# Two graph-attention layers on one core: the adjacency matrix transposed by VectorE instead of by DMA, with the nodes in another order

## The chip, the core and the metric

The kernel runs on one core of a Trainium2 chip. The core has a matrix engine (TensorE, in the profile PE, with its weight loads apart as PEld), a vector engine (VectorE, DVE), an activation engine (ScalarE, ACT), a general engine (GpSimd, POOL), a queue processor (SyncE, SP) and 16 DMA engines that all queues share. The metric is the device time of one execution in microseconds. A change of less than about 2% counts as none here.

## The reference

There are 8192 nodes with 128 features and a dense 0/1 adjacency matrix of 8192 x 8192 int32 (268 MB). Each layer is a pre-norm residual block, `x = x + GAT(relu(layernorm(x)))`:

```
layer 0 (2 heads of 64):  e = leaky_relu(s1[i] + s2[j], 0.2);  att = softmax_j(where(adj[i,j] == 1, e, -9e15));  out_i = sum_j att[i,j] * W3h[j]
layer 1 (8 heads of 16):  scores = leaky_relu(s_src[i] + s_dst[j] + a_b, 0.2);  masked by adj, softmax over j;  elu(sum_j attn * h_j + h)
```

The kernel never forms the 8192 x 8192 scores. exp(leaky_relu(s1+s2)) is a product of a function of i and a function of j, one pair of functions where s1+s2 is positive and another pair where it is negative. So a 0/1 mask "adjacent and negative" and a mask "adjacent and positive" (layer 0), or "adjacent" and "adjacent and negative" (layer 1), are multiplied on TensorE with tables that depend on j alone, and the factors of i are put on afterwards.

## The kernel before

**Stages.** Prologue 0 (layernorm, projections, tables), layer 0, prologue 1, layer 1, and a closing stage (elu and residual). Between stages every engine waits for all the others (`phase_over`).

**Tables.** In a prologue DVE copies the projections out of PSUM (L454); then for each of 32 groups of two node blocks POOL multiplies them with the exponentials (`pro_pool`, L389 twice and L391), ACT rounds the product to bf16 (L524), DVE subtracts (L444), ACT rounds again (L527), and DVE subtracts again (L448). Three bf16 parts stand for one f32 table.

**Layer 0** walks 16 chunks of 512 rows i. In each chunk there are 16 groups k of 4 blocks of 128 columns j. For each group ACT writes six 128x512 signs (`side0`, L669) and DVE two (`compare0`, L723) into an 8-bit mask; DVE ANDs it with the adjacency (`keep_minus0`, L740), makes the other mask with XOR (`make_plus0`, L745), and TensorE multiplies 64 mask blocks of 128x128, as weights, with 195 columns of the table (L789). Four mask buffers (`SLOTS`) go round; DVE and ACT make groups 0 and 1 of the next chunk before they copy the sums of this one out (`copy_out0`, L687). TensorE's loop is a hardware loop of one chunk a turn (L778). ACT's and DVE's are hardware loops of two chunks a turn (`pair_loops0`, L691), with the last two chunks behind them.

**The adjacency** must lie with j on the partitions. A piece is 512 rows i by 2048 columns j, four pieces a chunk. POOL issues two casting DMAs a piece (int32 to 8 bit, `load0`, L658) into `nat`, SP four DMA transposes (L805) from `nat` into `adjT`, and SP one store of `adjT` to `adjT8` in DRAM (L810), which layer 1 reads. A DMA transpose moves two-byte elements, so two 8-bit columns stay side by side: a mask's innermost pair (`PAIR` = 2) holds two blocks j, and a weight load reads with a step of 2 bytes. `nat` and `adjT` have two buffers each. Between these DMAs POOL also normalises the sums of the chunk before (`norm`, L862 to L877), one of four steps behind each of the loads of pieces 1, 2 and 3 (two behind the last): the load of piece 2 is issued behind the first step, which waits for the sums of the finished chunk.

**Layer 1** walks 4 ranges of 2048 rows, 8 heads and 16 groups: DVE (L957) and ACT (L939) compare, DVE ANDs (L970), TensorE multiplies (L1061, L1068), SP loads `adjT8` (L1081).

Of the kernel before, what the change touches and what calls it, by code (L numbers as in the profile page):

```python
# [33 lines left out]
PAIR = 2  # L34
# [13 lines left out]
def gat_kernel(nc, x, adj, W1, b1, W2, b2, W3, W3T, b3, a, Ww, WwT, Wb, aw, ab, ident_in, out):  # L48
# [14 lines left out]
    with ctx:  # L63
# [13 lines left out]
        adjT8 = scratch("adjT8", [NCH, P, NB // PAIR, CH * PAIR], u8)  # L77
# [72 lines left out]
        nat = [r.take(bf16, IB, JP0 * P // PAIR) for _ in range(S0)]  # L150
        adjT = [r.take(bf16, JP0 // PAIR, CH) for _ in range(S0)]
        mminus = [r.take(fp8, H0, GJ0 // PAIR, CH, PAIR) for _ in range(SLOTS)]
        mplus = [r.take(fp8, H0, GJ0 // PAIR, CH, PAIR) for _ in range(SLOTS)]
# [4 lines left out]
        adj8 = [r.take(fp8, WIDE, GJ1 // PAIR, CH, PAIR) for _ in range(SLOTS)]  # L158
        mask8 = [r.take(fp8, WIDE, GJ1 // PAIR, CH, PAIR) for _ in range(SLOTS)]
# [47 lines left out]
        xv = x.rearrange("(b p t) d -> p b (t d)", p=P, t=PAIR)  # L207

        def paired(tile):
            return tile.rearrange("p (b t) d -> p b (t d)", t=PAIR)  # L210

        def half_slice(a, b):
            return slice(a // PAIR, b // PAIR)
# [121 lines left out]

        def pro_sync(p):
            for g in range(LG):
                if p.l == 1 and g == LG - 1:
                    sync.wait_ge(x1_last, 16)
                rows = x_all[:, g * LB:(g + 1) * LB, :]  # L340
                if p.l == 0:
                    sync.dma_start(paired(rows), xv[:, half_slice(g * LB, (g + 1) * LB), :]).then_inc(p.x_in[g], 16)
                else:
                    sync.dma_start(rows, x1_dram[:, g * LB:(g + 1) * LB, :]).then_inc(p.x_in[g], 16)
# [9 lines left out]
            sync.dma_start(s1_rows[p.l], rows_sb[p.H:2 * p.H, :]).then_inc(p.s["rows_stored"], 16)  # L354
            sync.wait_ge(p.s["rows_stored"], 16)
# [3 lines left out]
        def pro_pool(p):  # L359
# [32 lines left out]

        def pro_dve(p):
# [80 lines left out]
        def pro_act(p):  # L474
            H, HD, K = p.H, p.HD, p.K
            if p.l == 0:
                load_weights(act, 0)

# [50 lines left out]
            act.wait_ge(p.s["rows_stored"], 16)  # L529
# [56 lines left out]
        def norm_last():  # L586
# [29 lines left out]
            dve.wait_ge(x_chunk_in, 16 * NCH)  # L616
# [180 lines left out]
        def main0_sync():  # L797
# [15 lines left out]
            for q in range(NP0):  # L813
                piece(0, q, True)
                if q >= 1:
                    store(0, q - 1)
# [502 lines left out]
```

## Time and profile before

| | us |
|---|---|
| median of 3 runs | 4238.77 (4227.17 to 4380.54) |
| the profiled execution | 4234.09 |
| its span in the profile | 4232.4 |
| prologue 0, to the first matmul of layer 0 | 0 to 178.6 |
| layer 0 | 178.6 to 1667.1 |
| prologue 1 | 1667.1 to 1820.2 |
| layer 1 | 1820.2 to 4174.7 |
| closing stage | 4174.7 to 4232.4 |

In the profile a row of the timeline gives the start, the duration, the engine, the line, output and input, and how many instructions were merged; behind it in brackets stands the idle time before it and what ended it. A row of the groups gives the busy time in all, the mean in ns of one, and the idle time before with its causes.

### The profile page before, as it was taken

To read this page: it belongs to the slowest core of one execution; us is meant where nothing else is said; L and a number is where in the kernel's file an instruction comes from. 1 tells how busy PE (TensorE), PEld (TensorE's weight loads), DVE (VectorE), ACT (ScalarE), POOL (GpSimd) and SP (SyncE) were. 2 spreads that over 40 slices of the span, in tenths; PEclk is the share of its full clock that TensorE was granted. 3 is DMA by queue.
4 is the path that set the end of the run, shared out by engine and by line. 5 is a ranking of instruction groups with operands and counts; after the bars stand their busy time and mean duration, and the time that the engine had idled before them with its cause. 6 is when DMAs were issued, how large, how long until landed. Compare 5 with 4: busy or idle time off the path is not lost.

```text
span 4232.4 us, 128357 instructions
## 1 busy us (share of the span) xinstructions
PE 3790.2 (90%) x53730; PEld 3369.2 (80%) x53730; DVE 3553.4 (84%) x3055; ACT 3443.6 (81%) x3105; POOL 1304.8 (31%) x1322
## 2 busy tenths in 40 slices
PE   4399999999999997469999999999899999999994
PEld 3399999999999997357878778787788887787883
DVE  7566565666666566889999999999999999999998
ACT  4466666666666664589999999999899999999994
POOL 6334334444434343612121211212121221212120
PEclk8699999999999998789999999999999999999997
DMA  1699998899999885257777777777677777777776
GB/s 45 85 146 155 143 160 147 138 142 156 156 143 145 149 146 123 77 178 245 248 253 248 243 242 253 247 248 254 220 258 247 254 246 234 250 248 252 247 244 225
DMA packets 613400, 829.57 MB, mean 196 GB/s; under 512 B 285166, under 2 KB 294128, under 8 KB 600112
## 3 DMA queue, kind: packets, MB, share of 16 engines
q1 hardware_dynamic: 569528, 733.56, 57.2%
q0 software_dynamic: 37728, 78.39, 17.4%
q10 hardware_dynamic: 5538, 8.85, 0.9%
q8 instruction: 464, 7.60, 0.7%
q14 instruction: 142, 1.16, 0.1%
HBM read 871.76 MB, written 83.17 MB: 226 GB/s over the span
## 4 chain that ended last, share of the span: by engine, by line
PE 73%; DVE 13%; issue 6%; ACT 3%; DMA 2%; POOL 2%; SPq 1%; POOLq 1%; DVEq 0%; ACTq 0%
PE bank L789 31%; PE bank L1068 28%; PE bank L1061 12%; DVE work L970 4%; DVE work L957 3%; ACT work L939 2%; POOL work L389 1%; SPq L805 1%; DVE work L444 1%; PE bank L578 1%; POOLq L204 1%; DVE Xt L448 1%; DMA work<-in_adj 1%; DMA work<-adjT 1%; DVE work L986 1%
## 5 line engine op out<-in xcount | busy, mean ns | idle before, releaser
L939 ACT ACTIVATE work<-work,s_all 128x2048 int8<-128x2048 f32 x1216 | 2304.2, 1994 | 41.4 <-PE bank L1068 35.6
L1068 PEld LDWEIGHTS bank<-Xt,work 128*128 128x128 fp8e4 x32768 | 1533.5, 97 | 198.1 <-issue 131.1
L1068 PE MATMUL bank<-Xt,work 128*128 128x102 bf16 x32768 | 1571.2, 208 | 87.3 <-DVE work L970 83.6
L789 PE MATMUL bank<-Xt,work 128*128 128x195 bf16 x16384 | 1436.0, 249 | 119.5 <-DVE work L745 70.4
L789 PEld LDWEIGHTS bank<-Xt,work 128*128 128x128 fp8e4 x16384 | 1424.6, 98 | 130.9 <-issue 123.8
L669 ACT ACTIVATE work<-work,s_all 128x512 int8<-128x512 f32 x1536 | 967.5, 713 | 423.5 <-PE bank L789 377.0
L970 DVE TENSOR_TENSOR work<-work 128x2048 int32<-128x2048 int32 x512 | 1210.9, 2365 | 6.2 <-ACT work L939 6.2
L957 DVE TENSOR_SCALAR work<-work,s_all 128x2048 fp8e4<-128x2048 f32 x832 | 1076.0, 1324 | 9.5 <-DMA work<-s_rows 5.0
L1061 PE MATMUL bank<-Xt,work 128*128 128x408 bf16 x4096 | 831.0, 344 | 50.7 <-PEq L1045 36.8
L740 DVE TENSOR_TENSOR work<-work 128x1024 int32<-128x1024 int32 x256 | 339.1, 1324 | 499.5 <-DMA work<-work 261.0
L1061 PEld LDWEIGHTS bank<-Xt,work 128*128 128x128 fp8e4 x4096 | 367.7, 96 | 317.4 <-issue 55.5
L1133 POOL TENSOR_TENSOR x_in<-x_in,Ai 128x272 f32<-128x272 f32 x32 | 48.7, 1522 | 1801.4 <-DVE work L986 1801.4
L745 DVE TENSOR_TENSOR work<-work 128x1024 int32<-128x1024 int32 x256 | 326.9, 1277 | 0.1
L723 DVE TENSOR_SCALAR work<-work,s_all 128x512 fp8e4<-128x512 f32 x512 | 272.5, 574 | 54.3 <-PE bank L789 27.8
L862 POOL TENSOR_TENSOR work<-work,Ai 128x390 f32<-128x390 f32 x60 | 51.9, 865 | 490.7 <-ACT work L687 487.4
L658 POOL DMA_DIRECT2D work<-in_adj x128 | 94.4, 740 | 247.4 <-DMA work<-work 175.8
L389 POOL TENSOR_TENSOR work<-work 128x256 f32<-128x256 f32 x128 | 109.0, 871 | 62.4 <-ACT work L514 42.3
L687 ACT COPY work<-bank 128x390 f32<-128x390 f32 x64 | 26.3, 498 | 107.3 <-PE bank L789 107.3
L578 PE MATMUL bank<-wcat,work 128*128 128x132 f32 (+1 forms) x256 | 44.2, 348 | 65.7 <-DVE work L454 65.6
L578 PEld LDWEIGHTS bank<-wcat,work 128*128 128x128 f32 x256 | 42.9, 253 | 66.9 <-DVE work L454 66.9
L1135 POOL TENSOR_TENSOR work<-work,Ai 128x272 f32<-128x272 f32 x32 | 84.9, 2653 | 0.0
L864 POOL TENSOR_TENSOR w<-work 128x390 f32<-128x390 f32 x60 | 73.6, 1226 | 10.7 <-POOL work L863 10.7
(109 smaller groups left out, 1578.7 us busy)
## 6 DMA issues: line engine op xcount, KB each, us to landing
work<-adjT SPq DMA_DIRECT2D x512, 1024.0 KB, 5.3
work<-in_adj POOLq DMA_DIRECT2D x128, 512.0 KB, 13.2
adjT<-work SPq DMA_DIRECT2D x64, 1024.0 KB, 5.3
work<-s_rows SPq DMA_DIRECT2D x32, 1024.0 KB, 7.9
work<-s_rows ACTq DMA_DIRECT2D x16, 512.0 KB, 6.7
work<-x_dram SPq DMA_DIRECT2D x16, 512.0 KB, 6.7
work<-in_x SPq DMA_DIRECT2D x8, 512.0 KB, 9.8
work<-work SPq DMA_TRANSPOSE x256, 4.8
```

Source lines behind the costliest of these rows:

```text
L389: pool.tensor_tensor(o[:, :, :, t, 0:HD], Vv.rearrange("p b (h d) -> p b h d", h=H), bc(bexp[:, bl, 0:H, t], HD), ALU.mult)
L578: last = nc.tensor.matmul(bank[t % 4][:, b * p.VW:(b + 1) * p.VW], hT[:, (2 * t + b) * P:(2 * t + b + 1) * P], wcat[p.l][:, 0:p.VW], start ...
L669: last = nc.scalar.activation(mminus[k % SLOTS][:, h, j // PAIR, :, j % PAIR].bitcast(i8), s1bc0[slot][:, h, :], ACT.Sign, bias=s2_all[:, ...
L723: last = nc.vector.tensor_scalar(mminus[k % SLOTS][:, h, j // PAIR, :, j % PAIR], s1bc0[slot][:, h, :], s2_all[:, k * GJ0 + j, h:h + 1], 0 ...
L740: nc.vector.tensor_tensor(m, m, adj_words0(k), ALU.bitwise_and).then_inc(minus_ready0, 1)
L745: nc.vector.tensor_tensor(words0(mplus[k % SLOTS]), words0(mminus[k % SLOTS]), adj_words0(k), ALU.bitwise_xor).then_inc(plus_ready0, 1)
L789: last = nc.tensor.matmul(bank[n][:, t * PARTS * K0:(t + 1) * PARTS * K0], m[k % SLOTS][:, h, j // PAIR, i * P:(i + 1) * P, j % PAIR], X0[ ...
L939: last = nc.scalar.activation(mask8[k % SLOTS][:, :, j // PAIR, :, j % PAIR].bitcast(i8), s1, ACT.Sign, bias=s2_all[:, k * GJ1 + j, h:h + 1])
L957: last = nc.vector.tensor_scalar(mask8[k % SLOTS][:, :, j // PAIR, :, j % PAIR], s1, s2_all[:, k * GJ1 + j, h:h + 1], 0.0, ALU.add, ALU.is ...
L970: nc.vector.tensor_tensor(m, m, words1(adj8[k % SLOTS]), ALU.bitwise_and).then_inc(mask_ready, 1)
L1061: last = nc.tensor.matmul(acc[:, 0:H1 * PARTS * K1].rearrange("p (h k) -> p h k", h=H1), adj8[k % SLOTS][:, i // IB, j // PAIR, i % IB * P ...
L1068: last = nc.tensor.matmul(acc[:, n * M1:(n + 1) * M1], mask8[k % SLOTS][:, i // IB, j // PAIR, i % IB * P:(i % IB + 1) * P, j % PAIR], X1[ ...
```

## The change

**What it does.** `PAIR` = 2 becomes `QUAD` = 4: four 8-bit columns j make one 4-byte word, a mask holds its four blocks j side by side, and a weight load reads with a step of 4 bytes. The DMA transposes are gone. DVE transposes 32x32 blocks of such words instead (`transpose0`, one instruction of 128x512 words a group, three groups ahead). It cannot move data between quarters of the partitions, so the nodes are numbered anew: the adjacency is loaded in four DMAs a piece, one for each band of 32 partitions, with runs of 512 elements in place of 2048, and x, the scores and the output are loaded and stored by bands or in shorter runs. TensorE's layer-0 loop is written out (16 chunks, no hardware loop), DVE's two-chunk loop has its first two chunks in front of it, ACT's is as it was. The table products move from POOL to DVE (`product`), so POOL issues the first adjacency loads as soon as the last projection is in PSUM. In prologue 1 the wait for the last chunk of layer 0 (`x1_last`) stands ahead of the second load instead of the eighth.

```diff
-PAIR = 2
+QUAD = 4
+SQ = 32
 def pro_sync(p):
     for g in range(LG):
-        if p.l == 1 and g == LG - 1:
+        if p.l == 1 and g == 1:
             sync.wait_ge(x1_last, 16)
...
-            for g in range(4 * GQ):
...
+            def product(g):   # pro_dve
+                if g >= XS:
+                    dve.wait_ge(p.s["lo_done"], g - XS + 1)
...
+                for t in range(2):
+                    nc.vector.tensor_tensor(o[:, :, :, t, 0:HD], Vv.rearrange("p b (h d) -> p b h d", h=H),
+                                            bc(bexp[:, bl, 0:H, t], HD), ALU.mult)
+                nc.vector.tensor_copy(o[:, :, :, :, HD], bexp[:, bl, 0:H, :]).then_inc(p.s["xf_ready"], 1)
...
 def pro_act(p):
     if p.l == 0:
+        for g in range(2):
+            x_load(act, p, g, (2, 3))
         load_weights(act, 0)
+        for g in range(2, LG):
+            x_load(act, p, g, (2, 3))
...
-adj_v = adj.rearrange("(c b p t) (q j) -> c q p b t j", b=IB // PAIR, p=P, t=PAIR, j=JP0 * P)
+adj_v = adj.rearrange("(m c r t) (g q j) -> c t g q r m j", c=NCH // QUAD, r=SQ, t=QUAD, g=PG, j=JP0 * SQ)
 def load0(c, q):
     s = q % S0
-    for b in range(HALVES):
-        pool.dma_start(nat[s][:, b * PAIR:(b + 1) * PAIR, :].bitcast(fp8), adj_v[c, q, :, b]).then_inc(nat_in[s], 16)
+    for g in range(PG):
+        pool.dma_start(nat[s][band(g), :, :], adj_v[c // QUAD, c % QUAD, g, q]).then_inc(nat_in[s], 16)
...
+def transpose0(c, k):
+    s = k // QP % S0
+    first = isinstance(c, int) and c == 0 and k < QP * S0
+    if k % QP == 0:
+        wait_alone(dve, nat_in[s], at(c, 16 * PG * NP0 // S0, 16 * PG * (k // QP // S0 + 1)))
+        if not first:
+            wait_alone(dve, adj_stored[s], at(c, 16 * NP0 // S0, 16 * (k // QP // S0)))
+    if not first:
+        wait_alone(dve, plus_ready0, at(c, NG0, k + 1 - QP * S0))
+    m = nat[s].rearrange("p m j -> p (m j)").bitcast(i32).rearrange("p (g i c s) -> p g i c s", g=PG, i=IB, s=SQ)
+    o = quad0(k).rearrange("p (i g r) -> p g i r", i=IB, g=PG)
+    nc.vector.transpose(o, m[:, :, :, k % QP, :]).then_inc(transposed, 1)
 def main0_dve():
+    for k in range(LEAD):        # LEAD = 3
+        transpose0(0, k)
...
     make_plus0(c, k)
+    if k + LEAD < NG0:
+        transpose0(c, k + LEAD)
+    elif following:
+        transpose0(following[0], k + LEAD - NG0)
...
 def main0_pe():
-    with pe.Fori(0, NCH) as c:
+    for c in range(NCH):
...
 def main0_sync():
-    for i in range(IB):
-        sync.dma_start_transpose(adjT[s][:, :, i * P:(i + 1) * P], nat[s][:, i, :]).then_inc(transposed[s], 16)
...
 def fin_sync():
     def store(t):
         sync.wait_ge(fin_done, t + 1)
-        sync.dma_start(outv[:, half_slice(t * FB, (t + 1) * FB), :], paired(fin_e[t % FS])).then_inc(out_stored[t % FS], 16)
+        for g in range(PG):
+            sync.dma_start(outq[t * FB // IW, g, :, pieces(t), :], quads(fin_e[t % FS][band(g), :, :])).then_inc(out_stored[t % FS], 16)
```

**How it moves instructions.** The first place is DVE's queue in layer 0, from one AND to the next. Before, a group is the AND (L740), two compares (L723) and the XOR (L745); `transposed1` is the arrival of a DMA transpose:

```order
L740 TENSOR_TENSOR work<-work 128x1024 [waits transposed1,side_act0,side_dve0]
L199 REGISTER_ALU
L723 TENSOR_SCALAR work<-work,s_all 128x512 [waits masks_free0]
L723 TENSOR_SCALAR work<-work,s_all 128x512
L745 TENSOR_TENSOR work<-work 128x1024 [waits minus_ready0]
```

Of the change, from the end of the prologue (L459 and L463 are the two subtractions of the tables) into the first groups, where L771 is the AND, L741 the compares and L776 the XOR:

```order
L463 TENSOR_TENSOR Xt<-work,Xt 128x8x65 [waits l0_mid_done] x2
L763 STREAM_TRANSPOSE work<-work 128x4x4x32 [waits phase_end,nat_in0]
L763 STREAM_TRANSPOSE work<-work 128x4x4x32 x2
L741 TENSOR_SCALAR work<-work,s_all 128x512 [waits s1bc_in0,masks_free0]
L741 TENSOR_SCALAR work<-work,s_all 128x512
L771 TENSOR_TENSOR work<-work 128x1024 [waits transposed,side_act0,side_dve0]
L741 TENSOR_SCALAR work<-work,s_all 128x512 [waits masks_free0]
L741 TENSOR_SCALAR work<-work,s_all 128x512
L776 TENSOR_TENSOR work<-work 128x1024 [waits minus_ready0]
```

One transpose a group has come into DVE's queue behind the XOR, and the wait for the loaded piece (`nat_in`) with it. The second place is POOL's queue around the load of piece 2, at the end of the first step of `norm` (L905 and L908 are its last two operations). Of the change:

```order
L905 TENSOR_TENSOR w<-w,rec 128x2x64 [waits pool_step0]
L908 TENSOR_TENSOR x_in<-x_in,w 128x128 [waits pool_step0,x_chunk_in]
L676 DMA work<-in_adj 32x16x512 [waits pool_step0,transposed]
L676 DMA work<-in_adj 32x16x512 x3
L893 TENSOR_TENSOR work<-work,Ai 128x2x195
```

and before:

```order
L877 TENSOR_TENSOR x_in<-x_in,w 128x128
L658 DMA work<-in_adj 128x2x2048 x2
L862 TENSOR_TENSOR work<-work,Ai 128x2x195
```

The place of the load in the queue is the same, behind the step of `norm`; two DMAs of 256 runs have become four of 512 runs.

## Rows read from the trace of the kernel before

**Rows 1.** Part 1 of the page: busy time, share, instructions of each engine.

```profile
PE 3790.2 (90%) x53730; PEld 3369.2 (80%) x53730; DVE 3553.4 (84%) x3055; ACT 3443.6 (81%) x3105; POOL 1304.8 (31%) x1322
```

**Rows 2.** Table by stage: busy time of each engine, granted clock, DMA share, GB/s.

```profile
200.00:1500.00 1300.00, 1252.54 (x14288) 1242.78 (x14287) 816.28 (x952) 866.03 (x1397) 557.44 (x724) 0.98 0.93 148
...
2600.00:3600.00 1000.00, 957.10 (x15688) 796.96 (x15686) 994.12 (x671) 981.99 (x519) 203.23 (x111) 0.99 0.75 246
```

**Rows 3.** Waits of layer 0 (us, times, longest), and five us behind one chunk's start.

```profile
PE bank L789 <- issue: 46.3, 14, 4.2
...
549.32:554.32 5.00, 5.00 (x31) 4.49 (x32) 0.00 (x0) 3.86 (x7) 3.37 (x9) 0.50 0.55 220
```

**Rows 4.** Timeline of layer 0: one chunk's matmuls, then around another chunk's start.

```profile
364.74 88.57 PE L789 MATMUL bank<-Xt,work 128*128 128x195 bf16 x1024 [2.77 <-issue]
...
639.78 0.51 PE L789 MATMUL bank<-Xt,work 128*128 128x195 bf16 x4
...
643.50 89.97 PE L789 MATMUL bank<-Xt,work 128*128 128x195 bf16 x1024 [3.21 <-issue]
...
652.47 1.53 POOL L658 DMA_DIRECT2D work<-in_adj  x2 [0.68 <-POOL x_in L877]
...
668.22 13.51 SPq L805 DMA_TRANSPOSE work<-work  x4
```

**Rows 5.** Chain of waits at a boundary where ACT's loop returns (start, us).

```profile
922.43 3.60 issue
...
936.64 0.14 issue
```

**Rows 6.** Groups of instructions, shapes kept apart.

```profile
L740 DVE TENSOR_TENSOR work<-work 128x1024 int32<-128x1024 int32 x256 | 339.1, 1324 | 499.5 <-DMA work<-work 261.0 <-ACT work L669 238.1
L745 DVE TENSOR_TENSOR work<-work 128x1024 int32<-128x1024 int32 x256 | 326.9, 1277 | 0.1
L723 DVE TENSOR_SCALAR work<-work,s_all 128x512 fp8e4<-128x512 f32 x512 | 272.5, 574 | 54.3 <-PE bank L789 27.8 <-DMA work<-s_rows 25.2
...
L1006 DVE TENSOR_TENSOR work<-work 128x512 f32<-128x512 f32 x16 | 11.1, 692 | 2.3
```

**Rows 7.** DMA queues (packets, MB, share): of 142-165, 300-1200, 2000-3000.

```profile
q0 software_dynamic: 1088, 2.10, 92.9%
q1 hardware_dynamic: 174633, 83.33, 42.2%
...
q1 hardware_dynamic: 118014, 244.30, 74.1%
```

**Rows 8.** End of prologue 0: timeline, then groups of 60 to 145 us.

```profile
111.99 0.19 DVE L463 TENSOR_TENSOR Xt<-work,Smax 128x32 f32<-128x32 f32 x1
...
142.05 3.11 POOL L658 DMA_DIRECT2D work<-in_adj  x4
...
143.43 1.48 DVE L448 TENSOR_TENSOR Xt<-work,Xt 128x520 bf16<-128x520 f32 x2
...
164.82 22.59 SPq L805 DMA_TRANSPOSE work<-work  x8
...
L444 DVE TENSOR_TENSOR work<-work,Xt 128x520 f32<-128x520 f32 x32 | 29.0, 908 | 6.4 <-ACT Xt L524 5.8
```

**Rows 9.** Timeline of prologue 1 around the end of the last chunk.

```profile
1679.22 0.36 ACTq L622 DMA_DIRECT2D x_dram<-x_in  x1
...
1680.37 1.21 DVE L409 TENSOR_REDUCE work<-work 128x8 f32<-128x1024 f32 x1
```

**Rows 10.** Timeline of layer 1, then groups of instructions.

```profile
2985.02 3.07 PEld L1068 LDWEIGHTS bank<-Xt,work 128*128 128x128 fp8e4 x64
...
L1068 PEld LDWEIGHTS bank<-Xt,work 128*128 128x128 fp8e4 x32768 | 1533.5, 97 | 198.1 <-issue 131.1
...
L578 PEld LDWEIGHTS bank<-wcat,work 128*128 128x128 f32 x256 | 42.9, 253 | 66.9 <-DVE work L454 66.9
```

**Rows 11.** Timeline of the closing stage.

```profile
4209.34 0.39 SPq L1187 DMA_DIRECT2D out<-work  x1
```

More of the change, by code:

```diff
@@ L149, in gat_kernel @@
         r = Region(0, WORK, work)
[L150 to L153, printed above, removed]
+        nat = [r.take(fp8, CH // SQ, JP0 * SQ) for _ in range(S0)]
+        adjT = [r.take(fp8, JP0 // QUAD, CH, QUAD) for _ in range(S0)]
+        mminus = [r.take(fp8, H0, GJ0 // QUAD, CH, QUAD) for _ in range(SLOTS)]
+        mplus = [r.take(fp8, H0, GJ0 // QUAD, CH, QUAD) for _ in range(SLOTS)]
         s1bc0 = [r.take(f32, H0, CH) for _ in range(2)]
@@ L157, in gat_kernel @@
         r = Region(0, WORK, work)
-        adj8 = [r.take(fp8, WIDE, GJ1 // PAIR, CH, PAIR) for _ in range(SLOTS)]
-        mask8 = [r.take(fp8, WIDE, GJ1 // PAIR, CH, PAIR) for _ in range(SLOTS)]
+        adj8 = [r.take(fp8, WIDE, GJ1 // QUAD, CH, QUAD) for _ in range(SLOTS)]
+        mask8 = [r.take(fp8, WIDE, GJ1 // QUAD, CH, QUAD) for _ in range(SLOTS)]
         s1bc1 = [r.take(f32, CW) for _ in range(2)]
@@ L205, in phase_over, with band, quads @@
             eng.wait_ge(phase_end, 5 * k)
[L207 to L213, printed above, removed]
+        PG = P // SQ
+        xq = x.rearrange("(g c s t) d -> g s c (t d)", g=PG, s=SQ, t=QUAD)
+        def band(g):
+            return slice(g * SQ, (g + 1) * SQ)
+        def quads(tile):
+            return tile.rearrange("p (c t) d -> p c (t d)", t=QUAD)
         LG = 8
@@ L341, in pro_sync @@
                 if p.l == 0:
-                    sync.dma_start(paired(rows), xv[:, half_slice(g * LB, (g + 1) * LB), :]).then_inc(p.x_in[g], 16)
+                    x_load(sync, p, g, (0, 1))
                 else:
@@ L797, in main0_sync @@
         def main0_sync():
[L798 to L805 removed]
             def store(c, q):
                 s = q % S0
[L809 to L824 removed]
+                wait_alone(sync, transposed, at(c, NG0, (q + 1) * QP))
+                sync.dma_start(adjT8[c, :, q * JP0 // QUAD:(q + 1) * JP0 // QUAD, :].rearrange("p j n -> p (j n)"),
+                               adjT[s].rearrange("p j n t -> p (j n t)").bitcast(u8)).then_inc(adj_stored[s], 16)
+            with sync.Fori(0, NCH) as c:
+                for q in range(NP0):
+                    store(c, q)
             for s in range(S0):
@@ L926, in gat_kernel, with spread @@
         agg_stored = sem("agg_stored")
+        def spread(t):
+            return t.rearrange("p (i c a) d -> c p i (a d)", i=IB, a=WIDE)
         def sum_bank(h, t):
@@ L1171, in gat_kernel, with pieces, part @@
         KEPT = NF - IW // FB
+        def pieces(t):
+            return slice(t * FB % IW // WIDE, (t * FB % IW + FB) // WIDE)
+        def part(src, t):
+            return spread(src)[t * FB // IW, :, pieces(t), :]
         def fin_sync():
```

140 lines of the change are left out of this document (70 added, 70 removed).

## The prediction, made blind

> **What bounds the kernel now.** I read the page's first part, then a table by stage, then the timeline of one chunk, of both prologues and of the end. TensorE is busy 90% of the span [rows 1], but the share hides two limits [rows 2]. In layer 1 DVE is busy 994 of 1000 us, ACT 982, TensorE 957: DVE sets the pace, and TensorE is hardly behind. In layer 0 TensorE is busy 1252.5 of 1300 us, DVE 816, and the DMA engines 93%. So layer 0 is TensorE's, and what DMA transposes cost there is hidden, however full the DMA engines are. What TensorE loses in layer 0 is at chunk boundaries: 14 gaps of 46.3 us in all, put down to "issue", the return of its loop [rows 3]. Behind a gap the clock is often at its lower level: 31 matmuls in 5 us at a granted clock of 0.50 [rows 3]. A chunk is 1024 matmuls in 88.57 us where the start is nearly warm and in 89.97 behind this cold one [rows 4]; at full clock I take 88.1 us, 5.5 a group. 16 chunks would take 1410 us, and layer 0 took 1488.5 (178.6 to 1667.1): 15 boundaries of 5 us, 3.3 idle and some 1.7 of slow clock, and a cold start.
>
> **The change, part by part.**
>
> *Boundaries.* With the loop written out TensorE goes on as soon as masks and banks allow. The masks of two groups lie ready; the eight banks are copied out beside the last matmuls, and by their order I allow 0.5 us. That is the gain at the nine boundaries where ACT's loop does not return: 5.0 - 0.5 = 4.5 us each, 40 us. At the other six ACT copies until 922.43, loses 3.60 us to its own return, and only then makes the signs of group 2; the masks are ready at 936.64, 15.1 us behind the last matmul [rows 5]. TensorE has 0.5 + 11.0 us of work, so it now stalls 3.6 us two groups later, and the clock may fall there as it did before. In place of 5 us plus the 0.7 stall stand 0.5 + 3.6 + 1.6: nothing gained. Layer 0: **-40**; at worst 0, at best -75 (no boundary costs anything).
>
> *The transposes on DVE.* 256 instructions of 512 words a lane. No row shows one. The nearest is a 512-element f32 operation at 0.692 us [rows 6]; below, 0.43 us (half the compare's two-port saving kept); above, twice the words, 1.28 us [rows 6]. I take 0.69, the row of the same length. A group of DVE is then 1.32 + 2 x 0.57 + 1.28 + 0.69 = 4.4 us against TensorE's 5.5, and at 1.28 still 5.0. So it costs nothing; the cover is gone at 1.8 us. [...]
>
> *The loads.* Bytes are as before, but each run is 2 KB read and 512 B written instead of 8 KB and 2 KB: 2048 packets a piece, 128 for each DMA engine. In 142 to 165 us nothing else ran: 0.929 x 23 x 16 / 1024 = 334 ns for a long packet [rows 7]. If only bytes count, a short one costs 84 ns. Layer 1's packets of 2 KB took 0.741 x 1000 x 16 / 118014 = 100 ns [rows 7]. The transposes' packets, under 512 B nearly all, cost 0.422 x 900 x 16 / 174633 = 35 ns, more than any fixed cost; so above 84 + 35 = 119. I take 100, being the row of the same read length: 12.8 us a piece. With the store of a piece (8 engines' packets of 8 KB each, 2.7 us) DMA is busy 15.5 of 22 us. Piece 2 is the tight one. It is issued 652.47 - 640.29 = 12.2 us behind the last matmul, behind a step of normalisation, and was transposable at 668.22 [rows 4]. Now it lands at 12.2 + 1 + 12.8 + 2.7 = 28.7 us. TensorE wants group 6's masks at 0.5 + 6 x 5.5 = 33.5, and DVE's transpose, AND, compares and XOR need 4.0 before it: 29.5. So 0.8 us to spare; at 119 ns a stall of 1.6 us at nine boundaries. I add **+3** (0 to +25). POOL's issues (four of some 0.95 us for two of 0.77) go out while data already flows.
>
> *Prologue 0.* Products leave POOL. L444 and L448 took 0.91 us each beside POOL and take 0.70 alone, 0.61 apart [rows 8]: 58 us become 39. Added: per group two products of 256 elements (0.34 apart) and a small copy (0.1), 32 x 0.8 = 26. Some 3 us more, as the first two products of each quarter wait for ACT. Sum +10 (-3 to +20). ACT issues 16 more loads of some 0.47 us ahead of its first square, of which all but 3 lie under the wait for the weights: +3 (0 to +8). Against this stands the drain: POOL issued its four loads at 142.05, the tables were done at 144.9, and everyone waited until 164.82 for 8 MB to land [rows 8]. POOL now issues at about 120 (the last scores of the projections stood at 111.99 [rows 8], and three quarters of DVE's +10 now lie ahead of them), right behind the last projection, and 23 us later they are there, under the tables, which end at 144.9 + 13 = 158. Boundary at 158 instead of 164.8: **-7** (-18 to +8). From there to the first matmul, 13.8 us, is the wait for the scores and ACT's first signs, with the three transposes beside it: 0.
>
> *Prologue 1.* The products cost +10 again. The second load of x now waits for the last chunk's store, issued at 1679.22; with a landing of 2 and then some 5 us, DVE's second reduction moves from 1680.37 [rows 9] to about 1686.5: +6. Sum **+16** (+2 to +28).
>
> *Layer 1.* The same loads, matmuls and compares. Masks are written with a step of 4 bytes, weights read so. f32 operations write at this step too, at the speed that their length explains. **0**, both of its risks among the rivals.
>
> *End.* Each 512 KB result is stored by four DMAs in place of one (0.39 us each [rows 11]), SP issues 7 a step, some 3.5 us, against DVE's 4.4: **+3** (+1 to +8), nearly all behind the last DVE operation. The Trainium skill (SBUF - State Buffer, "Door 1: The DMA port swizzle") says that 32 partitions reach 8 of 16 ports, about 189 GB/s at 1 MiB. By it, as an estimate, a last result of four such stores takes 2.8 us instead of 1.5, which is inside that term, and a 1 MB piece in four bands 5.6 us, below its read time. No row here shows a transfer of 32 partitions.
>
> Sum: -40 + 3 - 7 + 16 + 0 + 3 = **-25 us** on the profiled execution's 4234.1: **4209 us**. The median of the runs shown, 4238.8, is 5 us above that execution.
>
> **Rivals.** (1) *The loads land later than I think*, from 119 to 170 ns a packet: a stall of 1.6 to 8 us and a cold clock at each boundary, +35 to +110, say 4280. For it: a tight sum with 0.8 us to spare, and x in the same queue. Against: four times less DMA work beside it. 0.12. (2) *The loads become the bound*, the case on the slow side. The place is POOL's queue and the 16 DMA engines in layer 0; above (22 - 2.7) / 128 = 150 ns a packet all slack goes, and past 172 ns the pieces cannot keep a 22 us pace at all. At 200 ns a piece takes 28.3 us, 64 take 1811: 4209 + 380 = 4590. For it: four times the runs, generated by POOL's processor, and DVE's compares beside them. Against: 512 transfers of 2 KB packets at 100 ns. 0.06. A rule would have it so: the Trainium skill (SBUF - State Buffer, "SBUF: two separate sides") says that POOL cannot write descriptors while DVE runs a two-port operation. (3) *Weight loads at a step of 4 bytes are slower.* Now a run of 64 loads takes 3.07 us [rows 10], 48 ns each, and TensorE has 4% to spare: the cover is gone at 4 ns more. The bound from below is no loss, from above the f32 load of four-byte words, 253 ns against 97 [rows 10]. If 48 became 96, layer 1 grows by 64 x 0.048 x 512 = 1570 us: 5700. Only a bound: f32 weights differ in more than their step. 0.04. (4) *DVE's transposes take over 1.8 us*: DVE becomes layer 0's bound; at 2.5 us, 256 x 0.7 = +180, 4390. 0.03. (5) *The gap stays though the loop is written out*, because instructions must be fetched anyway: 4249. Against: layer 1's long straight loop body shows no such gap. 0.06. (6) *Layer 1 gets faster*: if masks of four blocks sped DVE and ACT up to TensorE's pace, 994 would become 957 [rows 2], and 2354 us shrink by 88: 4121. 0.05.
>
> **How the numbers follow.** The forecast has 0.64, with a range of its own of 4180 to 4245. Beyond it come (5) and most of (1). What one can tell from no change is 2%, 85 us: under 4149 faster, over 4319 slower. Faster: (6) and the best ends of all terms, 0.06. Slower: (2), (3), (4), and 0.01 of (1), 0.14. The same: 0.80. The 8-in-10 range is 4172 to 4275.
>
> **What would show it.** TensorE without "issue" gaps in layer 0, nine boundaries seamless and six with a stall of 3 to 4 us that DVE's XOR ends, two groups into the chunk. Layer 0 at 1450 us. Transposes at 0.7 us, 256 of them; DMA busy about 70% in layer 0 and no packets under 512 B but few; DVE's idle time ended by in_adj near zero. Prologue 0's boundary at 158, prologue 1 16 us longer, layer 1 within 5 us. I am wrong if DVE waits for in_adj in every chunk, if TensorE's spacing in layer 1 moves off 48 ns, or if the prologues lose more than 20 us together.

## The result: 14% slower, all of it in layer 1

The changed kernel takes 4827.27 us (median of 4 runs, 4825.3 to 4827.7), the kernel before 4234.44 (4 runs): a ratio of 1.1406, 95% interval 1.1383 to 1.1428. One of the four runs of the kernel before, of 4380.5 us, was a slow one and is left out of the ratio. I had forecast 4209 in a range of 4172 to 4275, and given a slower kernel a chance of 0.14. The profiled execution took 4825.3 us, its span is 4823.6.

| stage | before | after | difference | forecast |
|---|---|---|---|---|
| prologue 0, to the first matmul of layer 0 | 178.6 | 159.9 | -18.7 | -7 |
| layer 0, to its last matmul | 1488.5 | 1431.0 | -57.5 | -37 |
| prologue 1, to the first matmul of layer 1 | 154.2 | 155.7 | +1.5 | +16 |
| layer 1 | 2353.5 | 3017.0 | **+663.5** | 0 |
| closing stage | 57.7 | 60.0 | +2.3 | +3 |

The table of the kernel before puts the border between prologue 1 and layer 1 at 1820.2 us. The first matmul of layer 1 starts one us later, and it is what the table here counts by on both sides (1746.6 in the changed kernel):

```profile
1821.25 2.88 PE L1061 MATMUL bank<-Xt,work 128*128 128x408 bf16 x8 [36.79 <-PEq L1045]
```

Four of the five stages do about what was forecast, or better: together -72 us. Layer 1, in which the change only moves bytes, loses nine times that.

First the table by stage of the changed kernel (the stretch in us; its length; busy us of TensorE, its weight loads, DVE, ACT and POOL with the number of instructions; granted clock; DMA share; GB/s). It answers to [rows 2]:

```profile
200.00:1500.00 1300.00, 1293.96 (x14906) 1281.81 (x14904) 1018.97 (x1221) 1046.80 (x1449) 708.79 (x920) 1.00 0.76 107
2600.00:3600.00 1000.00, 815.79 (x12269) 672.58 (x12266) 824.26 (x526) 1000.00 (x405) 150.56 (x91) 0.93 0.60 193
```

In layer 0 TensorE was busy 1252.5 of 1300 us and is now busy 1294, at a granted clock of 1.00, and DMA has come down from 93% to 76%. In layer 1 ACT has gone from 982 to 1000 of 1000 us, with 405 signs where there were 519. DVE, the bound before at 994, idles 176 us, and TensorE 184. The bound has changed engines, and the new one is never idle. Its rows among the groups of instructions, with DVE's:

```profile
L973 ACT ACTIVATE work<-work,s_all 128x2048 int8<-128x2048 f32 x1216 | 3006.4, 2680 | 5.9 <-DMA work<-s_rows 5.9
L991 DVE TENSOR_SCALAR work<-work,s_all 128x2048 fp8e4<-128x2048 f32 x832 | 1221.2, 1515 | 7.2 <-DMA work<-s_rows 5.1
L1004 DVE TENSOR_TENSOR work<-work 128x2048 int32<-128x2048 int32 x512 | 1188.4, 2321 | 532.6 <-ACT work L973 532.5
```

and the same of the kernel before (two rows that I had looked past, of the engine that was "not the bound"):

```profile
L939 ACT ACTIVATE work<-work,s_all 128x2048 int8<-128x2048 f32 x1216 | 2304.2, 1994 | 41.4 <-PE bank L1068 35.6 <-DMA work<-s_rows 5.7
...
L957 DVE TENSOR_SCALAR work<-work,s_all 128x2048 fp8e4<-128x2048 f32 x832 | 1076.0, 1324 | 9.5 <-DMA work<-s_rows 5.0 <-issue 4.3
```

The means overlap from one instruction to the next, so I take the pace, busy time by count. ACT's sign of 128x2048: 2304.2 / 1216 = 1.895 us before, 3006.4 / 1216 = 2.472 after. That is 702 us more, of which 41.4 - 5.9 = 35 us were idle before: 667, where layer 1 lost 663.5. DVE's compare went from 1.293 to 1.468 us, hidden now. DVE's AND on whole words did not slow down. The waits say who is late for whom:

```profile
DVE work L1004 <- ACT work L973: 532.5, 336, 2.5
PE bank L1102 <- DVE work L1004: 525.7, 325, 11.2
```

DVE waits 532.5 us for signs, and TensorE 525.7 for DVE. One such round in the timeline:

```profile
2999.49 22.37 ACT L973 ACTIVATE work<-work,s_all 128x2048 int8<-128x2048 f32 x9
...
3012.32 2.29 DVE L1004 TENSOR_TENSOR work<-work 128x2048 int32<-128x2048 int32 x1 [1.27 <-ACT work L973]
3012.69 1.23 PEld L1095 LDWEIGHTS bank<-Xt,work 128*128 128x128 fp8e4 x8
...
3014.72 2.97 PEld L1102 LDWEIGHTS bank<-Xt,work 128*128 128x128 fp8e4 x64 [0.80 <-issue]
```

Nine signs in 22.37 us, 2.49 each; DVE's AND behind them; and 64 weight loads in 2.97 us, not slower than in [rows 10] (3.07), though they read with a step of 4 bytes now.

Layer 0 shows what the forecast hoped for, and more. This is TensorE's timeline:

```profile
199.81 931.27 PE L834 MATMUL bank<-Xt,work 128*128 128x195 bf16 x10692
1131.63 223.52 PE L834 MATMUL bank<-Xt,work 128*128 128x195 bf16 x2560 [0.55 <-DVE work L776]
```

10692 matmuls in one row, over ten chunk boundaries with no gap that the timeline shows.

### The profile page after: what moved, and what is told of

Read it like the earlier page. It is cut to its first block, busy times and chain, and to the rows that moved or that the text cites. A ratio compares the mean times of both kernels' runs of the same rounds, so it can differ in the third digit from the quotient of the medians.

```text
span 4823.6 us, 128601 instructions
## 1 busy us (share of the span) xinstructions
PE 3977.0 (82%) x53730; PEld 3496.4 (72%) x53730; DVE 3895.7 (81%) x3503; ACT 4310.1 (89%) x3105; POOL 1257.1 (26%) x1306
## 4 chain that ended last, share of the span: by engine, by line
ACT 49%; PE 23%; issue 15%; DVE 6%; POOL 3%; DMA 3%; SPq 0%; ACTq 0%; DVEq 0%; POOLq 0%
ACT work L973 48%; PE bank L834 22%; DMA work<-in_adj 2%; DVE work L444 1%; DVE Xt L463 1%; DVE work L459 1%; POOL work L676 1%; PE bank L597 1%; ACTq L200 0%; POOL work L894 0%; POOL w L895 0%; DMA work<-agg_dram 0%; POOL rec L904 0%; POOL work L893 0%; DVE work L771 0%
## 5 line engine op out<-in xcount | busy, mean ns | idle before, releaser
L973 ACT ACTIVATE work<-work,s_all 128x2048 int8<-128x2048 f32 x1216 | 3006.4, 2680 | 5.9 <-DMA work<-s_rows 5.9
L1102 PEld LDWEIGHTS bank<-Xt,work 128*128 128x128 fp8e4 x32768 | 1671.0, 103 | 719.0 <-issue 693.1
L1102 PE MATMUL bank<-Xt,work 128*128 128x102 bf16 x32768 | 1726.0, 218 | 550.7 <-DVE work L1004 525.7
L1004 DVE TENSOR_TENSOR work<-work 128x2048 int32<-128x2048 int32 x512 | 1188.4, 2321 | 532.6 <-ACT work L973 532.5
L834 PEld LDWEIGHTS bank<-Xt,work 128*128 128x128 fp8e4 x16384 | 1410.5, 98 | 67.7 <-issue 66.0
L687 ACT ACTIVATE work<-work,s_all 128x512 int8<-128x512 f32 x1536 | 1131.1, 857 | 192.9 <-PE bank L834 186.3
L991 DVE TENSOR_SCALAR work<-work,s_all 128x2048 fp8e4<-128x2048 f32 x832 | 1221.2, 1515 | 7.2 <-DMA work<-s_rows 5.1
L1175 POOL TENSOR_TENSOR x_in<-x_in,Ai 128x272 f32<-128x272 f32 x32 | 95.4, 2980 | 2503.5 <-DVE work L1020 2503.5
L1095 PEld LDWEIGHTS bank<-Xt,work 128*128 128x128 fp8e4 x4096 | 373.9, 98 | 316.1 <-issue 58.1
L771 DVE TENSOR_TENSOR work<-work 128x1024 int32<-128x1024 int32 x256 | 329.6, 1287 | 121.1 <-ACT work L687 116.7
L776 DVE TENSOR_TENSOR work<-work 128x1024 int32<-128x1024 int32 x256 | 339.0, 1324 | 0.1
L763 DVE STREAM_TRANSPOSE work<-work 128x512 int32<-128x512 int32 x256 | 179.4, 702 | 179.8 <-DMA work<-in_adj 179.4
L741 DVE TENSOR_SCALAR work<-work,s_all 128x512 fp8e4<-128x512 f32 x512 | 316.4, 672 | 3.3 <-DMA work<-s_rows 3.3
L676 POOL DMA_DIRECT2D work<-in_adj x256 | 172.1, 683 | 247.8 <-DVE work L763 141.3
```

The lines of the kernel that those rows point to most:

```text
L676: pool.dma_start(nat[s][band(g), :, :], adj_v[c // QUAD, c % QUAD, g, q]).then_inc(nat_in[s], 16)
L687: last = nc.scalar.activation(mminus[k % SLOTS][:, h, j // QUAD, :, j % QUAD].bitcast(i8), s1bc0[slot][:, h, :], ACT.Sign, bias=s2_all[:, ...
L741: last = nc.vector.tensor_scalar(mminus[k % SLOTS][:, h, j // QUAD, :, j % QUAD], s1bc0[slot][:, h, :], s2_all[:, k * GJ0 + j, h:h + 1], 0 ...
L763: nc.vector.transpose(o, m[:, :, :, k % QP, :]).then_inc(transposed, 1)
L771: nc.vector.tensor_tensor(m, m, adj_words0(k), ALU.bitwise_and).then_inc(minus_ready0, 1)
L776: nc.vector.tensor_tensor(words0(mplus[k % SLOTS]), words0(mminus[k % SLOTS]), adj_words0(k), ALU.bitwise_xor).then_inc(plus_ready0, 1)
```

## Experiments

My theory once the result was known, **A**: an engine that writes 8-bit results with a step of 4 bytes is slower than with a step of 2, in itself. Its rival, **B**: ACT is slowed by company, by TensorE reading the masks at that step or by DVE writing beside it.

**The write alone.** A kernel of its own with signs and compares at several steps:

```
for u in range(4):
    last = nc.scalar.activation(t[n, s][:, u // s, 0:ln, u % s].bitcast(i8), s1[:, 0:ln], ACT.Sign, bias=s2[:, 0:1])
```

> A kernel of its own that computes none of the reference: ScalarE signs and VectorE compares of 128x2048 f32 into 8-bit tiles at a step of 1, 2, 4 and 8 bytes, each engine alone, then both at once; ScalarE also into int16 at a step of 2 elements and into int32 without a gap; then 64 weight loads from tiles of step 1, 2 and 4. Theory A (the write step itself costs): ScalarE alone takes about 1.90 us a sign at step 2 and 2.49 at step 4; VectorE alone 1.24 at step 2 and 1.42 at step 4. Theory B (the engines get into each other's way, or TensorE's reads into theirs, and only then does the step matter): alone, steps 2 and 4 take the same, within 3%, and they part when both engines run. If A holds, int32 without a gap (4 bytes from element to element too) tells whether it is the distance (2.49) or the written part of a word (1.90 or less). Weight loads: 48 ns each at every step if rival 3 of the prediction is as dead as the trace says.

The timeline; the first row is ACT alone, twelve signs each at steps 1, 2, 4 and 8, then int16 at a step of 2 elements, int32 without gaps, and DVE alone at steps 1, 2, 4, 8; the last row is TensorE's last 160 weight loads, from tiles of steps 1, 2 and 4. The rows of `bd` are DVE beside ACT, both at steps 1, 2, 4, and at last ACT at 1 and DVE at 4; each phase begins when both engines are through, so their starts also time ACT, the slower one:

```profile
18.24 131.35 ACT L52 ACTIVATE aa<-s 128x2048 int8<-128x2048 f32 x48
149.71 29.93 ACT L89 ACTIVATE half<-s 128x2048 int16<-128x2048 f32 x12
179.75 12.17 ACT L93 ACTIVATE full<-s 128x2048 int32<-128x2048 f32 x6
191.99 73.16 DVE L58 TENSOR_SCALAR dd<-s 128x2048 fp8e4<-128x2048 f32 x48 [175.12 <-ACTq L78]
...
265.30 14.69 DVE L58 TENSOR_SCALAR bd<-s 128x2048 fp8e4<-128x2048 f32 x12
288.42 14.71 DVE L58 TENSOR_SCALAR bd<-s 128x2048 fp8e4<-128x2048 f32 x12 [8.43 <-ACTq L78]
311.65 15.34 DVE L58 TENSOR_SCALAR bd<-s 128x2048 fp8e4<-128x2048 f32 x12 [8.53 <-ACTq L78]
341.16 15.39 DVE L58 TENSOR_SCALAR bd<-s 128x2048 fp8e4<-128x2048 f32 x12 [14.17 <-ACTq L78]
364.37 27.88 DVE L110 TENSOR_TENSOR wa<-wa,wb 128x2048 int32<-128x2048 int32 x12 [7.82 <-ACTq L78]
...
406.89 7.25 PEld L122 LDWEIGHTS bank<-bf,dd 128*128 128x128 fp8e4 x160 [0.41 <-issue]
```

Beside DVE, ACT's sign takes (288.42 - 265.30) / 12 = 1.93 us at step 1, 1.93 at step 2, (341.16 - 311.65) / 12 = 2.46 at step 4. Alone it is the same, as three cuts of the first row show, at steps 2, 4 and 8:

```profile
54.85 4.03 ACT L52 ACTIVATE aa<-s 128x2048 int8<-128x2048 f32 x2
...
74.47 4.96 ACT L52 ACTIVATE aa<-s 128x2048 int8<-128x2048 f32 x2
...
107.82 14.20 ACT L52 ACTIVATE aa<-s 128x2048 int8<-128x2048 f32 x3
```

Two signs in 4.03 and 4.96 us, three at step 8 in 14.2; and with 2 x 23.1 and 29.5 for the other three steps the 131.35 leave 55.6 for twelve at step 8, 4.6 each. int16 at a distance of 4 bytes takes 29.93 / 12 = 2.49, like the byte at 4; int32 without gaps, also 4 bytes from element to element, 2.03 with a wait behind each. DVE's compare takes 1.22, 1.23, 1.28: step 4 costs it 4%, where ACT pays 28%. A is right for ACT, without any company. DVE's 1.28 alone is below the 1.42 that A expected, and neither alone nor beside ACT does it reach the kernel's 1.468. The weight loads take 7.25 / 160 us, 45 ns each, with all three steps among them.

**More patterns, and company.** The same form with other types and lengths:

> A kernel of its own that computes none of the reference: more write patterns, each engine alone. Model W (what is paid is the span of bytes that a write with gaps covers, about 1.2 ns for 4 bytes on ScalarE): int8 at step 3 takes about 1.9 to 2.0 us for 128x2048, int16 and int32 without gaps about 1.9, int32 at a step of 2 elements (8 bytes) about 4.65; 128x512 at steps 1 and 2 about 0.6 us, at step 4 0.72. Model E (only elements smaller than a word pay for the gap): int32 at a step of 8 bytes stays at 1.9. VectorE: 3 as 2. Transposes of 512 four-byte and 1024 two-byte elements a lane: 0.7 us, and between 0.7 and 1.4. Last, ScalarE and VectorE at step 4 and at step 2, with TensorE's matmuls or with 1 MB loads beside them: the compare took 1.47 us in the changed kernel against 1.28 in the kernel of its own before this; whichever company brings that back (TensorE or DMA) is its cause, neither leaves it open.

```profile
9.65 24.83 ACT L80 ACTIVATE ta<-s 128x2048 int8<-128x2048 f32 x12
34.60 23.09 ACT L87 ACTIVATE ta<-s 128x2048 int16<-128x2048 f32 x12
57.81 24.47 ACT L94 ACTIVATE ta<-s 128x2048 int32<-128x2048 f32 x12
...
90.25 7.74 ACT L108 ACTIVATE ta<-s 128x512 int8<-128x512 f32 x12
98.11 9.01 ACT L115 ACTIVATE ta<-s 128x512 int8<-128x512 f32 x12
...
132.60 7.54 DVE L228 STREAM_TRANSPOSE tb<-tw 128x512 int32<-128x512 int32 x12
140.28 13.94 DVE L235 STREAM_TRANSPOSE tb<-tw 128x1024 bf16<-128x1024 bf16 x12
...
154.37 15.70 DVE L242 TENSOR_SCALAR tb<-s 128x2048 fp8e4<-128x2048 f32 x12
```

Step 3 takes 2.07 us (L80), int16 without gaps 1.92 (L87), and int32 at a distance of 8 bytes only 2.04 (L94), where a byte at 8 takes 4.6. So it is not the distance alone (model W, my favourite, falls): a whole word with a gap pays 6% at most (2.04 against 1.92), a byte 7% at a step of 3, 28% at 4 and more than double at 8. The last row is DVE's compare at step 4 beside TensorE's weight loads (and ACT's signs), 1.31 us; beside 1 MB loads it took 1.28. What makes it 1.468 in the kernel stays open.

**Only the write, in the changed kernel.** In layer 1 ACT's signs and DVE's compares are written into the same tiles through a view with the old pattern; all else is the change. The cut shows ACT's line, DVE's is turned in the same way. The bytes then stand in the wrong places of the masks.

```diff
+        wmask = [m.rearrange("p a j n t -> p a (j n t)").rearrange("p a (j n t) -> p a j n t", j=GJ1 // 2, t=2)
+                 for m in mask8]
...
-                last = nc.scalar.activation(mask8[k % SLOTS][:, :, j // QUAD, :, j % QUAD].bitcast(i8), s1, ACT.Sign,
+                last = nc.scalar.activation(wmask[k % SLOTS][:, :, j // 2, :, j % 2].bitcast(i8), s1, ACT.Sign,
```

> The changed kernel, in layer 1 alone ScalarE's signs and VectorE's compares written in the old pattern (two blocks side by side, a step of 2 bytes) into the same tiles; AND, weight loads and all else as in the change, so layer 1 multiplies masks whose bytes stand in the wrong place. Theory A (write step): signs come back to 1.90 us, compares to 1.30, layer 1 from 3017 to about 2355 us, the whole to 4165. Theory B (weight loads at a step of 4, or something else of the change slows layer 1): it stays above 2900 us, the whole near 4800.

It took 4164.1 us in one run (4238.3 for the kernel before on the same chip). It is a single run, as are a_step1, b_step4, a_bal and a_fori below; what is read from them is an effect of over 280 us or none, and in a_fori a stage of its trace. Its group of signs:

```profile
L975 ACT ACTIVATE work<-work,s_all 128x2048 int8<-128x2048 f32 x1216 | 2305.0, 1998 | 39.1 <-PE bank L1104 33.5 <-DMA work<-s_rows 5.6
```

Weight loads still read at a step of 4 here, and 32768 of them took 1537.1 us busy, against 1533.5 in [rows 10]. So B's first form is dead, and rival 3 of the prediction with it. The whole loss is in these two writes: 4827.3 - 4164.1 = 663 us. This run doesn't part ACT's write from DVE's; that it is ACT's follows from DVE's 532.5 us of waiting for ACT above, and from a_bal below. With no step at all (`t=1`):

> As the kernel before in this call, but the masks of layer 1 are written with no gap at all (step 1). If the cost grows with the step from 1 on, signs fall below 1.90 us and layer 1 below 2355, down to the bound of VectorE and TensorE at about 2280; if it starts only above step 2, layer 1 stays at 2355.

4163.9 us: steps 1 and 2 are one price, as in the kernel of its own.

**The mirror**: the kernel before, with the same two lines turned the other way (`t=4`).

> The mirror: the kernel before, only with the masks of layer 1 written at a step of 4 bytes (so the bytes stand in the wrong place), weight loads still at a step of 2, DMA transposes as they were. Theory A: layer 1 grows from 2354 to about 3010 us, the whole to 4890. Theory B: it stays at 2354, the whole at 4234.

```profile
L941 ACT ACTIVATE work<-work,s_all 128x2048 int8<-128x2048 f32 x1216 | 2988.9, 2744 | 6.1 <-DMA work<-s_rows 5.8 <-PE bank L1070 0.3
```

4886.4 us, ACT busy 999.7 of the 1000 us from 2600 to 3600, a pace of 2988.9 / 1216 = 2.46. DVE's compare is slower here too (1215.4 / 832 = 1.46), with weights read at step 2: so it isn't TensorE's reading at step 4 that slows DVE.

**Is ACT the bound, by how much?** The changed kernel with `SHARED = (4, 12)`: 34 of 64 signs on ACT instead of 38.

> The changed kernel with four signs a head moved from ScalarE to VectorE (34 in place of 38 of 64, SHARED of two groups instead of six). If ScalarE's pace of 2.47 us a sign is what bounds layer 1: ScalarE 1088 x 2.47 = 2690 us, VectorE 2512 + 128 x 1.47 = 2700, layer 1 from 3017 to about 2710, the whole to 4520. If something else bounds it, it stays near 3000.

```profile
L973 ACT ACTIVATE work<-work,s_all 128x2048 int8<-128x2048 f32 x1088 | 2704.0, 2663 | 28.8 <-PE bank L1102 22.9 <-DMA work<-s_rows 5.9
```

4545.4 us, 282 less; expected were 307. ACT's signs took 2704 us, with 29 us idle before them, and DVE now waits for them 102 us in all instead of 532. The sum by paces holds within 25 us, and shows about how far sharing alone can go: from 2600 to 3600 us ACT is busy 990 of 1000 us and DVE 960.

**The written-out loop, alone and taken back.** One line each: `for c in range(NCH)` into the kernel before, `with pe.Fori(0, NCH) as c` back into the change.

> The changed kernel with TensorE's layer-0 loop as a hardware loop again. If the written-out loop is what shortened layer 0, it grows back from 1431 us by 50 to 60 (15 gaps of 3 to 4 us and a cold clock behind each), the whole to about 4880; if the transposes' leaving the DMA engines did it, it stays within 10 us of 4825.

> The kernel before with one edit: TensorE's layer-0 loop written out. By the measured layer 0 of the change (1431 against 1488.5) 57 us less, about 4180; by the prediction's own step, with nothing gained at the six boundaries where ScalarE's loop returns, 40 less, about 4195. If that rival (5) is right, no change.

The loop taken back costs 43 us (4869.9, one run; in its trace layer 0 takes 1473.3 instead of 1431.0, which is the 43). But put into the kernel before it gave **nothing**: 4238.5 against 4237.2, ratio 1.0007, interval 0.9989 to 1.0024. The waits between 200 and 1560 us (us in all, times, longest), first of the kernel before (which goes with the one in [rows 3]), then with the loop written out:

```profile
DVE work L740 <- DMA work<-work: 232.1, 33, 11.5
```

```profile
DVE work L740 <- DMA work<-work: 374.8, 39, 18.6
...
PE bank L789 <- DVE work L745: 49.7, 19, 9.3
```

TensorE's 46.3 us of "issue" [rows 3] are gone, and 49.7 us of waiting for DVE have come, because DVE waits 375 us instead of 232 for DMA transposes. Layer 0 took 1496.4 us, against 1488.5 in the profiled execution before. But b_step4 has the layer 0 of the kernel before, instruction for instruction, and took 1496.6: so the 8 us are no loss by the loop, they are within what one kernel varies by. My reading, which no run tests apart, is that the gaps of TensorE's loop had been the slack in which a DMA path at 93% caught up; with them closed the DMA engines are at 95% from 300 to 1500 us. Everything of the change but the loop (a_fori, with the transposes on DVE) makes layer 0 15 us shorter than before, the loop alone nothing, the two together 57.5 shorter: neither is worth much without the other.

**Products and early loads alone**: b_pe, and the products on DVE, with the old layout and DMA transposes.

> The kernel before with two parts of the change and none of its layout: the written-out loop, and the table products on VectorE, so that the first adjacency loads start as soon as the projections are done. On top of b_pe: prologue 0 shorter by about 15 (the change: 18.7, but here the DMA transposes still follow the loads), prologue 1 within 5: about 4165, ratio to the kernel before 0.983.

4205.4 us, ratio 0.9923 (0.9894 to 0.9951). This and the three ratios below have intervals clear of 1, but all lie within the 2% that counts as none here; what is read from them is which stage moved. The first matmul of layer 0 starts at 158.3 where it was at 177.2 in b_pe, so the -18.7 of prologue 0 is this part. It missed the 4165 because layer 0 took 1481 us: DVE waited 372 us for DMA transposes here too.

**Keeping the gains.** The loss hangs on 4-byte words. With words of 2 bytes (QUAD = 2), nodes numbered to match and two transposes a group on DVE, the masks have the pattern of before:

> The change with words of two 8-bit columns instead of four: VectorE transposes 2-byte words (two instructions of 512 a lane for each group), the nodes are numbered accordingly, masks and adjT8 have the old pattern (write step 2). If the write step is the whole loss and the rest of the change its gain, layer 1 is 2354 us, layer 0 stays at 1431 (VectorE's group grows by some 0.5 us to 4.9 of 5.5), all in all about 4165, ratio 0.983. Rival: VectorE, with nearly twice the time for transposes, loses its lead over TensorE where POOL works beside it, and layer 0 grows by 20 us or more: above 4185.

4222.9 us, ratio 0.9957 (0.9943 to 0.9972). The signs are back at 2304 us, but layer 0 at 1489, and TensorE waited 42.7 us for DVE's XOR: this is the outcome of the rival. Its reason would be that DVE's twice as many transposes (0.63 us for 512 words of 4 bytes, 1.16 for 1024 of 2, L228 and L235 above) took its lead at chunk boundaries. To test that, moving one of the two compares of a group in layer 0 to ACT (`DVE0 = ((3, 1),)`) should bring the lead back:

> The kernel with two-byte words (c_pair), and in layer 0 one of the two compares of each group moved from VectorE to ScalarE. c_pair had lost the 57 us of layer 0 again, with a stall of 2 to 3 us that VectorE's XOR ends at each chunk boundary: VectorE's group is 2.60 + 2 x 0.62 + 1.2 = 5.0 us of TensorE's 5.5. With one compare it is 4.4, and ScalarE's is 7 x 0.63 = 4.4, both what the changed kernel has, whose layer 0 took 1431 us. If VectorE's lead is the reason, layer 0 comes to 1431 to 1440 and the whole to 4165 to 4175, ratio 0.983. Rival: the two-byte transposes or the narrower loads themselves hold it up; then it stays above 4200.

4212.2 us, ratio 0.9942 (0.9922 to 0.9963), a miss, where 4165 to 4175 were expected and the rival had said above 4200: layer 0 took 1477.7, so DVE's load explains 11.6 us of the 58 that c_pair had lost. DVE now waited for loads, as its row of waits says, where the changed kernel has 179.4 (below it c_pair7):

```profile
DVE work L763 <- DMA work<-in_adj: 179.4, 29, 10.4
```

```profile
DVE work L765 <- DMA work<-in_adj: 266.5, 28, 12.0
...
PE bank L837 <- DVE work L779: 22.8, 20, 4.2
```

Its load packets took 0.68 x 1200 x 16 / 112528 = 116 ns (the changed kernel's 0.616 x 1200 x 16 / 116960 = 101), and the load of piece 2 was issued behind a step of normalisation, as in the changed kernel. In the last experiment it goes ahead of that step, and the load of x ahead of it:

```diff
-            when = [min(NP0 // IB * (i + 1), NP0 - 1) for i in range(IB)]
+            when = [2, 2, 3, 3]
...
+                    if q == 1 and not first:
+                        x_chunk(c - 1)
```

> c_pair7 with POOL's work in another order: the load of x and then the load of piece 2 are issued ahead of the first step of normalisation, not behind it (its steps now stand behind the loads of pieces 2, 2, 3, 3). In c_pair7 VectorE waited 266 us for in_adj in 28 pieces, up to 12 us, and TensorE stalled 1 to 4 us at nearly every chunk boundary: layer 0 took 1478. The step takes POOL some 11 us of the 12 between the last matmul of a chunk and the issue. If that late load is what the two-byte version lacks against the change, layer 0 falls to 1435 to 1445 and the whole to about 4175. Rival: DMA time itself (116 ns a packet against 101) or VectorE's chain after the boundary sets it: within 10 us of 4212.

**4176.4 us, ratio 0.9862 (0.9836 to 0.9889)**: 13.5% under the changed kernel, and 1.4% under the kernel before, which is clear of noise and still under the 2% of the metric. The time is as expected. Layer 0 took 1445.8 us, and the waits are

```profile
DVE work L765 <- DMA work<-in_adj: 124.9, 14, 12.4
...
PE bank L837 <- DVE work L779: 3.3, 5, 2.0
```

14 waits for loads instead of 28, and TensorE hardly stalls. So the order of POOL's work, with the late load in it, was the larger part (32 us of 47) of what layer 0 of c_pair7 lacked against the change. Its packets still took longer than the change's, 0.696 x 1200 x 16 / 115141 = 116 ns; in this layout the rows of the adjacency that one DMA reads lie 2 rows apart instead of 4, and whether that is why was not tried.

## Why the prediction was wrong

**Layer 1: 0, measured +663.5.** This is the step that failed, and it failed in a sentence: "f32 operations write at this step too, at the speed that their length explains." An f32 result fills its word; a mask byte is a quarter of one. What the runs showed in its place: ACT's sign of 128x2048 takes 2.47 us at a step of 4 bytes instead of 1.90 at 2, and ACT is then the bound. The row that I leaned on was of another kind, and I gave the term no bounds because of it, although no row before shows an 8-bit write at a step of 4. Bounded as the other unknowns were (below nothing; above, ACT's 1.895 us doubled), with ACT busy 982 of 1000 us it would have read 0 to some +2300, and the nearest evidence, 18 us of slack in 1000, would have said that every per cent on ACT counts nearly in full. I asked that question of TensorE's reading (rival 3), where the trace shows 4% of slack, and of nobody's writing; rival 6 let ACT's pace move, but only for the better. Also, my part on what bounds layer 1 named DVE and TensorE and then dropped ACT, which stood between them in the same row.

**Boundaries: -40 for layer 0 (-37 with the loads), measured -57.5.** The gaps went as I said: no "issue" gap of TensorE is left, the granted clock is 1.00. That the loop alone would be worth 40 us was wrong, b_pe shows nothing gained; that the number came near is in part luck. The six boundaries at which ACT's loop returns were to gain nothing; they gained like the rest. ACT's own 20.5 us of "issue" before its signs (6 times) are in the trace before and are gone in the changed kernel's, though ACT's loop is the same code. They did not go with TensorE's loop: b_pe keeps 13.9 us of them, and a_fori has none. Why is open. What I had wrong in kind is the sentence "what DMA transposes cost there is hidden, however full the DMA engines are". It holds only beside TensorE's gaps. With the gaps closed, DVE's waits for DMA transposes grew to 375 us and TensorE waited for DVE (b_pe), and the transposes on DVE, which I had priced at nothing gained, are what lets the loop pay.

**Transposes.** Taken 0.69 us, measured 256 of them at 0.70 (179.4 us busy):

```profile
L763 DVE STREAM_TRANSPOSE work<-work 128x512 int32<-128x512 int32 x256 | 179.4, 702 | 179.8 <-DMA work<-in_adj 179.4
L741 DVE TENSOR_SCALAR work<-work,s_all 128x512 fp8e4<-128x512 f32 x512 | 316.4, 672 | 3.3 <-DMA work<-s_rows 3.3
```

The row of the same length was the right one. The compares beside it went from 574 to 672 ns, so a DVE group is 4.6 us and not 4.4, still under 5.5.

**Loads: +3.** Taken 100 ns a packet, measured 101. DVE waited for loads in 29 places, 179.4 us in all, where I had said near zero and had named it a sign of being wrong; but TensorE stalled only 2.8 us in all between 200 and 1560, so a wait of DVE was not yet a wait of TensorE. At one boundary the four loads of piece 2 and the first transpose of it are

```profile
706.26 2.67 POOL L676 DMA_DIRECT2D work<-in_adj  x4 [0.70 <-POOL x_in L908]
...
719.84 0.71 DVE L763 STREAM_TRANSPOSE work<-work 128x512 int32<-128x512 int32 x1 [0.79 <-DMA work<-in_adj]
```

13.6 us from issue to transpose, where I had summed 1 + 12.8 + 2.7 = 16.5. Rivals 1 and 2 did not happen. The rule of the Trainium skill that stood beside rival 2 (SBUF - State Buffer, "SBUF: two separate sides") says that POOL cannot write descriptors while DVE runs a two-port operation. DVE's compares here last 0.67 us and the piece came all the same; no run takes them away from beside the loads, so short stops of that kind are neither shown nor ruled out.

**Prologue 0: -7, measured -18.7.** POOL issued its loads from 112.9 on (I said 120), and DVE's tables ended at 146.3, not 158. The products cost about what I took (0.42 and 0.17 us a piece, 29 us for my 26) and the subtractions fell to 0.69 us, but I set the sum on top of DVE's old end, and that end also held idle time. From 60 us to the end of the tables DVE was busy 72.8 us before and 80.1 now, and idle 12.1 before and 6.2 now: nearly all of what was added went where it had been idle. **Prologue 1: +16, measured +1.5**: the wait for the last store is there (5.1 us before the second reduction), the +10 for products is not. **End: +3, measured +2.3.**

Rival 3 (weight loads at a step of 4) was right about the place and the stage, and wrong about the engine. With a chance of 0.04 and a price of 5700 it made the range no wider.

## What to carry to other kernels

A change of layout is paid by everyone who reads or writes it: list for each engine the element size, the step and the busy share, and bound each that no row shows, above all on an engine at 98%. An engine that "only" stands second is the bound after the next 2%. And a resource at 93% beside a gap is not slack: closing the gap (b_pe, nothing gained) and relieving the resource (a_fori, 15 us) had to be done together to give 57 us.

## What the runs showed of the hardware

- ACT's writes of 8-bit or 16-bit results with gaps: 128x2048 takes 1.93 us at steps of 1 and 2 bytes, 2.07 at 3, 2.46 to 2.49 at 4 (int8 and int16), 4.6 at 8; whole int32 words at 8 bytes 2.04. For 128x512, 0.645 us at step 2 and 0.75 at step 4. The Trainium skill (SBUF - State Buffer, "Door 1: The DMA port swizzle") says that one may stride for free within a 16-byte line, up to 16 int8 elements; for words at 8 bytes that nearly agrees, for ACT's bytes at 4 and 8 the measurement says otherwise.
- DVE's writes suffer less: 1.22, 1.23 and 1.28 us at 1, 2 and 4, and (73.16 - 14.7 - 14.7 - 15.3) / 12 = 2.4 at 8. In the kernel it took 1.468 at step 4 and 1.293 at step 2; the difference between 1.28 and 1.468 was not found.
- Weight loads of 8-bit tiles cost the same at steps of 2 and 4: 3.07 and 2.97 us for 64, and 1533.5 and 1537.1 us busy for 32768 (before and a_step2).
- DVE transposes 512 words of 4 bytes a lane in 0.63 us in a row, 1024 of 2 bytes in 1.16; in the kernels 512 of 4 bytes took 0.70 and 512 of 2 bytes 0.67 (c_pair7, median). So it pays by the element, not by the byte.
- TensorE's granted clock in layer 1 fell to 0.93 (0.99 before) once it waited for masks 325 times, 525.7 us in all, and was busy 816 of 1000 us instead of 957.
